# A transformer block with cross-attention: V's key groups in another order, and the cross-attention orders of all engines rewritten

## The diff under test

Units of V are projected in the order 0, 1, 2, 3, 4, 6, 5. In an even step, units 0, 1 and 2 go beside K's chunks 1, 2 and 0 of the next step, and nothing goes beside chunk 3; in the odd step, units 3, 4, 6 and 5 go beside chunks 1, 2, 3 and 0. The orders of all five engines in cross-attention are new; `x0`/`y0` now run two steps ahead in place of one.

```diff
     CROSS = Cross("ca", DC, M, 124, 512,
-                  "s4+-1 x0+1 a5 y0+1 s5+-1 a6 p3+-1 o+-2 p4+-1 s6+-1 x1+1 a0+1 y1+1 s0 n0 p5+-1 a1+1 n1 x2+1 s1 y2+1 a2+1  "
-                  "p6+-1 s2 p0 q+2 sum+-1 x3+1 a3+1 y3+1 n2 s3 a4+1 p1 p2 n3 bc+-1 n4",
-                  "ka0+1 am5 kt1+1 am6 nm kc1+1 n0 kl0+1 ad+-2 ka1+1 am0+1 kt2+1 kl1+1 n1 kc2+1 am1+1 kt3+1 am2+1 ka2+1 kc3+1  "
-                  "kl2+1 ka3+1 qt+2 rc+-1 qc+2 kl3+1 am3+1 kt0+2 am4+1 kc0+2 dv+-1",
-                  "e4+-1 kh0+1 qh+1 ve0+1 e5+-1 mr e6+-1 n0 ve1+1 kh1+1 e0 e1 ve2+1 oe+-1 kh2+1 kh3+1 e2 wh+3 ve3+1 n1 e3 xh  "
-                  "n2",
-                  "c4+-1 c5+-1 xl+-1 cf+-1 c6+-1 ql+1 wl+3 c1 c2 qa+2 c3",
-                  "wo+1 k2+1 k3+1 w+4 i+-1 k0+2 q+2 r+5 k1+2")
+                  "s4+-1 x1+1 a5 y1+1 s5+-1 a6 p3+-1 o+-2 p4+-1 x2+1 s6+-1 a0+1 y2+1 p5+-1 n0 n1 s0 x3+1 a1+1 y3+1 s1 a2+1  "
+                  "p6+-1 p0 sum+-1 q+2 n2 s2 x0+2 a3+1 y0+2 s3 a4+1 p1 p2 bc+-1 n3 n4",
+                  "ka1+1 am5 kt2+1 am6 kl1+1 nm ad+-2 kc2+1 ka2+1 am0+1 kt3+1 kl2+1 kc3+1 n0 am1+1 ka3+1 kt0+2 am2+1 n1 qt+2  "
+                  "kl3+1 kc0+2 qc+2 rc+-1 ka0+2 am3+1 kt1+2 am4+1 kc1+2 kl0+2 dv+-1",
+                  "e4+-1 kh1+1 ve1+1 e5+-1 mr e6+-1 kh2+1 ve2+1 n0 e0 kh3+1 oe+-1 e1 ve3+1 wh+4 e2 n1 ve0+2 kh0+2 e3 qh+2 n2  "
+                  "xh",
+                  "c4+-1 wl+3 c5+-1 cf+-1 c6+-1 c1 c2 qa+2 ql+1 c3 xl",
+                  "w+4 k2+1 wo k3+1 k0+2 q+2 r+6 i+-1 k1+2")
...
+        V_ORDER = [0, 1, 2, 3, 4, NU - 1, NU - 2]
+
         def v_group(J, k):
 
-            m, g = J // 2, ({0: 4, 1: 5, 3: 6}.get(k) if J % 2 else k)
-            return None if g is None else (m, g, m * NU + g + 1)
+            m, place = J // 2, 3 * (J % 2) + (k if J % 2 else {0: 0, 1: 1, 3: 2}.get(k, -1))
+            return None if place < 0 else (m, V_ORDER[place], m * NU + place + 1)
...
-                    wait(pe, x.ve, J // 2 * NU + c + 1)
+                    wait(pe, x.ve, J // 2 * NU + V_ORDER.index(c) + 1)
```

## The computation

```python
def _attn(xq, ctx, wq, wkv, wo, bo):
    q = _heads(xq @ wq)
    k, v = jnp.split(ctx @ wkv, 2, axis=-1)
    k = _heads(k)
    v = _heads(v)
    q = _rope(q, sq, cq)
    k = _rope(k, sk, ck)
    sim = jnp.einsum('bhnd,bhmd->bhnm', q, k) * DH ** (-0.5)
    a = jax.nn.softmax(sim, axis=-1)
    o = jnp.einsum('bhnm,bhmd->bhnd', a, v)
    o = o.transpose(0, 2, 1, 3).reshape(xq.shape[0], xq.shape[1], MID)
    return o @ wo + bo
...
attn_in = _adaln(x, cond, ln1_w, ln1_b, g1_w, g1_b, b1_w, b1_b)
x = _attn(attn_in, attn_in, sa_wq, sa_wkv, sa_wo, sa_bo) + x
cross_in = _adaln(x, cond, ln1_w, ln1_b, g1_w, g1_b, b1_w, b1_b)
ctx_n = _ln(context, ca_lnc_w, ca_lnc_b)
x = _attn(cross_in, ctx_n, ca_wq, ca_wkv, ca_wo, ca_bo) + x
ffn_in = _adaln(x, cond, ln2_w, ln2_b, g2_w, g2_b, b2_w, b2_b)
x = jax.nn.gelu(ffn_in @ ff_w1 + ff_b1, approximate=False) @ ff_w2 + ff_b2 + x
```

## The kernel as it stood

| | before |
|---|---|
| median of 3 runs | 1930.57 us |
| the profiled execution, its own time | 1934.22 us |
| its span in the profile | 1932.4 us |
| mean granted TensorE clock | 0.984 |
| PE busy | 1871.5 us (97%) |
| DVE busy | 1480.6 us (77%) |
| POOL busy | 1306.7 us (68%) |
| ACT busy | 978.1 us (51%) |
| chain that ended last | PE 81%, DVE 5%, issue 5%, DMA 4%, POOL 3% |

### Profiler output for the unedited kernel

One profiled execution on the slowest core, in us unless ns is written; L12 is line 12 of the kernel. 1 busy time (PEld: TensorE's weight loads), 2 busy tenths in 40 slices (PEclk: granted clock), 3 DMA queues, 4 the chain that ended last, 5 costly groups with the idle time before them and its releaser, 6 DMA issues.

```text
span 1932.4 us, 54308 instructions
## 1 busy us (share of the span) xinstructions
PE 1871.5 (97%) x20617; PEld 1422.7 (74%) x20617; DVE 1480.6 (77%) x2316; ACT 978.1 (51%) x1732; POOL 1306.7 (68%) x859
## 2 busy tenths in 40 slices
PE   7999999978999999999999999999999999999999
PEld 4666767757777777777777777777777777777764
DVE  4999989966777777777777777777777777777741
ACT  3455555534655555455445545545554455445444
POOL 4878756514877777677777766777777678777661
PEclk8999999978999999999999999999999999999999
DMA  5332233211111111111111111111111111111100
GB/s 175 116 87 87 86 103 89 79 33 47 52 54 47 52 49 47 55 49 52 50 49 49 47 51 51 47 54 52 49 47 49 52 53 48 52 49 47 53 26 22
DMA packets 159899, 113.84 MB, mean 59 GB/s; under 512 B 80928, under 2 KB 123808, under 8 KB 159648
## 3 DMA queue, kind: packets, MB, share of 16 engines
q1 hardware_dynamic: 122784, 110.09, 17.5%
q10 hardware_dynamic: 36864, 0.28, 1.0%
HBM read 31.21 MB, written 1.05 MB: 17 GB/s over the span
## 4 chain that ended last, share of the span: by engine, by line
PE 81%; DVE 5%; issue 5%; DMA 4%; POOL 3%; ACT 1%; SPq 1%; ACTq 0%; DVEq 0%; POOLq 0%
PE S L1602 22%; PE OB L1616 19%; PE PB L1513 9%; PE PB L1518 7%; PE S L1583 6%; DMA swapped<-turned 3%; PE S L1385 2%; PE PB L1351 1%; PE S L1636 1%; PE S L1645 1%; PE S L1474 1%; PE S L1627 1%; PE OB L1413 1%; PE OB L1396 1%; POOL psum_acc L769 1%
## 5 line engine op out<-in xcount | busy, mean ns | idle before, releaser
L825 POOL TENSOR_TENSOR psum_acc<-psum_acc,P 124x1024 f32<-124x1024 f32 x256 | 611.3, 2388 | 117.1 <-ACT P L1002 97.8
L1002 ACT ACTIVATE P<-S 124x1024 f32<-124x1024 f32 (+1 forms) x448 | 432.7, 966 | 416.3 <-PE S L1602 416.0
L1223 DVE TENSOR_REDUCE mxc<-S 128x2 f32<-128x1024 f32 x384 | 470.1, 1224 | 152.4 <-PE S L1583 148.3
L1518 PE MATMUL PB<-wsplit,ctxH 64*124 64x256 f32 x1632 | 309.3, 279 | 0.0
L1602 PE MATMUL S<-QH,KH 64*124 64x256 f32 (+1 forms) x1664 | 299.9, 307 | 8.7 <-ACT P L1002 6.1
L1513 PE MATMUL PB<-ctxH,wsplit 64*128 64x512 f32 x1004 | 298.1, 376 | 3.3 <-issue 2.3
L1616 PE MATMUL OB<-P,V 124*64 124x256 f32 (+1 forms) x2236 | 296.3, 389 | 0.0
L1602 PE MATMUL S<-MX,share 64*124 64x256 f32 (+1 forms) x1664 | 275.6, 279 | 0.0
L1602 PE MATMUL S<-QL,KH 64*124 64x256 f32 (+1 forms) x1664 | 275.1, 278 | 0.0
L1602 PE MATMUL S<-QH,KL 64*124 64x256 f32 (+1 forms) x1664 | 275.0, 278 | 0.0
L1602 PEld LDWEIGHTS S<-QH,KH 64*124 64x124 f32 (+1 forms) x1664 | 206.6, 181 | 85.5 <-issue 61.3
(11 more groups left out here) (192 smaller groups left out, 4078.3 us busy)
## 6 DMA issues: line engine op xcount, KB each, us to landing
swapped<-turned SPq DMA_DIRECT2D x512, 128.0 KB, 2.0
kv_w<-sa_kv_dram SPq DMA_DIRECT2D x64, 128.0 KB, 2.3
qswapped<-qturned SPq DMA_DIRECT2D x128, 64.0 KB, 1.9
ctxT_all<-ctx_dram SPq DMA_DIRECT2D x8, 624.0 KB, 4.6
q_w<-sa_wq_dram SPq DMA_DIRECT2D x64, 64.0 KB, 2.0
q_w<-ca_wq_dram SPq DMA_DIRECT2D x64, 64.0 KB, 2.1
o_room<-ca_wo_dram SPq DMA_DIRECT2D x64, 64.0 KB, 2.1
swapped<-turned SPq DMA_DIRECT2D x128, 16.2 KB, 1.8
```

Source lines behind the costliest of these rows:

```text
L825: pool.tensor_tensor(acc, acc, P_of(J, c)[0:rows, :, 0:w], ALU.add).then_inc(x.acc, 1)
L1002: act.activation(P_of(J, c)[0:rows, :, 0:w], SP[0:rows, :, 0:w], ACT.Exp, scale=SCALE).then_inc(x.e, 1)
L1223: dve.tensor_reduce(mxc[:, t, :, c:c + 1], MP[:, :, 0:w], AX.X, ALU.max).then_inc(x.am, 1)
L1518: last_v = pe.matmul(out, context, weights, start=(not second and k == 0), stop=(second and k == len(values) - 1))
```

## Timing with the edit

New time over old: 1.0111, so slower.

The kernel takes 1952.83 us (median of 4 runs, 1948.27 to 1954.99) against 1930.84 us before (now the median of 4 runs): ratio 1.0111, 95% interval 1.0089 to 1.0133. It is 22 us slower. The prediction said 1924 us, with a range that ended at 1943.

What follows compares the result with a forecast made beforehand. The prediction took TensorE to bound cross-attention; -0.7 us gained and +0.6 us added gave -0.1 us a step, about -7 us over 64 steps, so 1924 us, with a range of 1904 to 1943.

Steps and rivals of the forecast that it cites:

- The bound: Cross-attention: TensorE bounds it with 64 steps of about 22.3 us and hardly an idle gap; only new waits on it cost.
- the wait: Between p6 and p0 on TensorE: p0 waits for ScalarE's copy of OB, 1.2 us where matmuls alone need 0.45 us.
- 0.5 us net: From p6 to p0: the copy's wait adds 0.7 us, less the little lost there before, say 0.5 us a step.
- Another 0.1 us: On VectorE: the query's rotation stands before a3 with K's work between, perhaps 0.1 us a step more.
- the gain, -0.7 us a step: TensorE's cross-attention step: 0.5 us less from a1 to p6 and 0.2 us less for one matmul change fewer.
- 0.5 us a step less: Stretch a1 to p6: other work between a1 and a2, short K chunk alone or with V's one-tile unit, saves 0.5 us.
- 0.2 us: TensorE's order: p6 and p0 as neighbours save one change between full-array and half-array matmuls, an estimated 0.2 us a step.
- The rival in the prediction: VectorE's nm behind a K subtraction delays MX; s0 may wait some 0.3 us every step, about 1943 us; slower: chance 0.28.
- The forecast 1943 us for that path: Whole kernel's time if s0 waits some 0.3 us every step for MX; also the upper end of the range.

## Afterwards

### Why the prediction was wrong

**The main cause.** In the new order of TensorE's words the last product of a step (p6) and the first of the next (p0) are neighbours, and both write OB, a PSUM bank that exists once. p0 therefore waits in nearly every one of the 64 steps until ScalarE has copied the result out; in the old order a word of scores (s2) stood between the two and covered the copy. It is 1.14 us from p6 to p0 where 0.48 us are enough. With this wait alone taken away from the new kernel it took 1925.7 us in place of 1952.8; with this adjacency alone put into the old kernel it took 1970.2 us in place of 1928.7, and 1924.3 us once the copy no longer held p0 up. The rest of the change is worth next to nothing: 1925.7 us against 1929.0 before, an interval that holds 1.

**The bound and the wait were seen rightly.** The prediction said that TensorE bounds the stage, that only new waits on it cost, that p0 would wait for the copy, and 1.2 us from p6 to p0; that is 1.14 us. It booked 0.5 us net for it. In the new kernel the wait's removal gave 27 us, 0.42 us a step; in the old kernel the adjacency cost 41 us, 0.65 us a step. This term was of the right size. Another 0.1 us, booked for the query's rotation before a3, didn't show: TensorE doesn't wait for the rotation in the new kernel between 500 and 1860 us, where it waited 4.6 us in 9 steps before.

**The step that failed is the gain, -0.7 us a step.** It was to pay for the copy and more. With the copy's wait gone from the new kernel, all that is left of it is 0.05 us a step (3 us). Its parts:

- "0.5 us a step less" for V's units beside other chunks of K and for more work between a1 and a2 (two words of scores for the maximum). It was read from the stretch from a1 to p6, which held K's 65-key chunk: 2.81 us in even steps and 2.37 us in odd ones. Bringing the even steps to the time of the odd ones is worth half of 0.44 us, 0.22 us a step, and the odd ones have nothing to give: there VectorE's maximum sets the time from a1 to a2, 1.94 us, and it stayed so when the one-tile unit of V was put beside the chunk. In the new kernel the stretch takes 2.34 / 2.35 us, 0.24 us a step less. The new assignment of V put alone into the old kernel brought it to 2.37 us in all steps and took 1922.6 us against 1928.7, 6 us or 0.10 us a step. In the longer stretch from the output projection (o) to p6, to whose other end the new order moves the short chunk, the new kernel gains 0.30 us in the median step and 0.08 us in the mean.
- The part of that gain which is lost in the mean goes to held-up steps. Between 500 and 1860 us TensorE waits 5.9 us in 12 steps for the maximum's rows and 9.9 us in 12 steps for a K bank that VectorE empties late after a late transfer; before it was 2.5 us in 4 steps, and 4.6 us in 9 for q's rotation. The mean step lies above the sum of the medians of its stretches by 0.33 us where it was 0.18 us: some 10 us of the 22. That is read from traces; no run isolated it.
- "0.2 us" for one change fewer between full-array and half-array matmuls (contractions over more than 64 rows, and over 64). s2 no longer parts p6 from p0 in the new kernel, and the rows put it at some 0.13 us a step (an estimate: the words from p6 to the next pair of K and V take 3.58 us in the old order, and 3.45 us in the new one if p0 followed p6 by 0.48 us). No run isolated it, and with the copy's wait gone it didn't reach the step: the stretch from p6 to the spread inverse (bc) took 8.52 us, as before; the row sums then waited 0.10 us for a bank. From p6 to the next word it is 0.58 us in the old order, where that word is a half-array one, and 0.48 us to p0 with nothing to wait for. The Trainium skill, page "TensorEngine Tiling (Array Packing)", section "Tiling Modes", says that changing the tiling mode drains TensorE; the trace agrees in that the word behind a change starts 0.1 us later.

**The rival in the prediction was the wrong one.** It feared that nm, VectorE's last reduction of the maxima, moved behind a subtraction for K, would bring the rows of the maximum (MX) late to the first scores of a step (s0), by 0.3 us every step. s0 waited in 12 of some 60 steps only, and with nm put back first the kernel took 1955.1 us, no less than 1952.8. The forecast 1943 us for that path, and the range's end there, left no room for the case in which the gain doesn't come while the known cost does: 0.5 us a step alone is 1930.8 + 32 = 1963 us. The measured time lay between that and the forecast.

**What held the new order together.** With s2 put back between p6 and p0 in the new kernel, to cover the copy, it took 2027.4 us: in one of its steps s2 waits 0.39 us for the exponential of the scores before it (s1), and x0, the next pair of K and V, 0.81 us for a subtraction that VectorE does behind q's rotation. The same s2 had covered those distances.

### What to carry to other kernels

Before two words that write the same single bank are made neighbours, price the evacuation as a distance (here 0.69 us until the reader starts, 0.38 us for the copy, 0.06 us back) and look for what else could lie in it. A gain that is read as the difference of two kinds of step has an upper bound: half the difference, if nothing shortens the faster kind. Here VectorE's 1.94 us from one maximum to the next set the faster kind, so 0.22 us a step was to be had in that stretch where 0.5 us was booked. A change must be counted in the whole order: a half-array word moved from between two full-array words to between two others saves nothing. A word that is moved should be listed with every distance that it fills, not only with the one in question.

### What the runs showed of the hardware

Matmuls on the lower and the upper 64 rows of the array overlap across words: in the kernel before, with V's unit on one half and little K on the other, the first score matmuls of the next word start before the last matmuls of V do. TensorE's timeline there:

```profile
921.28 0.40 PE L1518 MATMUL PB<-wsplit,ctxH 64*124 64x256 f32 x2
921.41 0.38 PE L1602 MATMUL S<-QH,KH 64*124 64x256 f32 x1
921.52 0.28 PE L1518 MATMUL PB<-wsplit,ctxL 64*124 64x256 f32 x1
921.63 0.28 PE L1602 MATMUL S<-QH,KL 64*124 64x256 f32 x1
```

So an uneven pair of K and V can cost less than its longer half suggests: K's short chunk with a full unit of V takes 0.44 us more than without one (2.81 against 2.37 us), though that unit is 2 x 6 matmuls that start 0.12 us apart, an estimated 1.4 us if they ran with the other half idle. How much of the difference is overlap isn't shown, as the 2.37 us are themselves held up by VectorE's maximum.
